# Another explicit order of all engines' calls in a two-layer adaLN, attention and mixture kernel on eight cores

## The chip, the cores and the metric

One Trainium2 chip, 8 cores, each with its own 16 of the 128 batches of 32 tokens, so 512 tokens of width 128 a core. The cores exchange nothing. The metric is the device time of one execution in microseconds (us), that of the slowest core, as a median of runs.

## The reference

Two layers on x of shape (128, 32, 128), with a condition vector of 64 per batch. Each layer is an attention part and a feed-forward part, each fed by a conditioned map of x, and each added to x:

```python
x = x + L0_attn(L0_cond(x, cond))      # adapter with gamma, beta from cond; then
                                       # layer norm, 16 heads of 64, rotary, softmax, output projection
x = x + L0_ffn(L0_cond2(x, cond))      # style-modulated linear; then 8 experts of 256 (top 2) and a shared one
x = x + L1_attn(L1_cond(x, cond))      # modulated linear, attention over the 16 heads of each token,
                                       # modulated linear; then a linear recurrence over 32 steps with
                                       # an 8x8 system solved for each token and head, gate, norm, output
x = x + L1_ffn(L1_cond2(x, cond))      # linear with weights generated from cond; then
                                       # RMS norm and 8 experts of 256 (top 2), and the input once more
```

All tensors are float32.

## The kernel before

A core holds its 512 tokens as 4 tiles of 128 for the first attention, and as 2 chunks of 256 for everything behind it (c = 0 and 1). All weights are loaded at the start, by DMAs on SP's queue; they have landed by some 47 us. Every step of an engine is a small Python function that waits on semaphores for what it reads and for the buffers that it overwrites, issues its instructions and signals. The order of an engine's queue is the order in which these functions are called, written out by hand in a long list at the end of `tensor`, `scalar`, `gpsimd` and `vector`. An engine takes its list strictly in order: a call that waits holds up all behind it.

**First attention, tile t.** On TensorE `a_queries(t)`, `a_keys(t)`, `a_values(t)` project (line 263), `a_qkT(t, i)` transposes the rotated queries (i = 0) or keys (i = 1; line 297), `a_scores` (line 310), `a_pv` (probabilities times values, line 320) and `a_y` (output projection, line 329). On VectorE `a_rope(t, i, step)` rotates with the steps c (a multiply by the cosines, line 427), s1 and s2 (line 436) and a (the sum, line 432, of which POOL does three eighths in its own `a_rope(t, i)`, line 397); `a_max`, `a_sub`, `a_total`, `a_over` are the softmax, `a_probsT` the transposition in blocks of 32 (line 511), `a_x1` the residual. ScalarE copies out of PSUM (`a_qT`, `a_kT` in two halves at line 366, `a_v`, `a_oT`), and takes the exponential `a_exp`. POOL also has `a_rstd`, `a_xb` (the output bias) and `a_probs`. The adapter for tokens 256 to 511 (`a_gate(1)`, `a_ups(1, i)`, `a_res(1)`, `a_stats`, `a_norm`, `a_turn`) lies between these. The queries live in PSUM banks 0 and 1, the keys in 2 and 3, and a projection of the next tile waits until ScalarE has copied the last one's transposes.

**Set-up.** `gates`, `sums`, `squared_weights`, `styles`, `demodulations`, `key_demodulation` and `key_demodulation_rows` make the styles and demodulations from the condition; `softplus_in`, `softplus`, `softplus_out` a vector of the recurrence; `generated_weights` those of the last conditioned map.

**Experts.** Half an expert on one chunk is a unit. `unit_up(u)` is two matmuls (lines 875 and 876) into one of three PSUM banks, `unit_silu(u)` on ScalarE and `unit_mul(u)` on VectorE (line 1931) take it out, `unit_down(u)` (line 896) projects back, and `unit_up(u + 3)` waits for `unit_mul(u)`. `expert_scale` (ScalarE) weighs an expert's result, and `expert_add` (POOL) or `unit_sum` (TensorE, line 905) adds it up. Units 0 to 17 are chunk 0 of the first mixture, 18 to 35 chunk 1, 36 to 51 chunk 0 of the second mixture and 52 to 67 chunk 1. `f_x1T`, `f_xm`, `f_y`, `f_yT`, `f_r0`, `f_logits`, `f_e0` and `f_weights` prepare the first mixture and its router.

**Second layer.** `k_...(c, ...)` is the attention over heads (products of 128x1152 at line 2079, `k_exp`, `k_weighted`, `k_mix` on TensorE at line 1000). `m_...(c, ...)` is the recurrence: states on TensorE (`m_states`, line 1080), copied by ScalarE (`m_keep`) into 8x8 systems, which VectorE eliminates for all tokens and heads at once (`m_diagonal` at line 2223, `m_pivot`, `m_column`, `m_products`, `m_differences`, `m_back`, `m_out_of_above`); then `m_query_rows`, `m_queries`, `m_key_query`, `m_decayed`, `m_outputs`, and `m_gate` (result: og). `s_...(c)` is the norm of that, the output projection, the generated map and the second router: `s_norm...`, `s_ogT`, `s_x3T`, `s_t`, `s_z`, `s_squares` (line 2349), POOL's `s_rz`, `s_zn`, `s_znT`, `s_r1`, `s_logits`, `s_weights`. `s_early(c)` (lines 1129 and 1130) starts its sums. The second mixture's units of a chunk wait for that chunk's `s_znT`.

## Time and profile before

| | |
|---|---|
| median of 3 runs | 314.08 us (311.88 to 315.5) |
| profiled execution | 314.52 us, span of its slowest core (core 6) 312.9 us |
| busy on core 6 | TensorE 259.2, VectorE 195.4, ScalarE 119.9, POOL 47.9 us |
| instructions on core 6 | TensorE 2635, VectorE 475, ScalarE 281, POOL 64 |

The profile is that of the slowest core. Times in its rows are from the start of its span. PE is TensorE, DVE VectorE, ACT ScalarE. A row of a timeline has the start, the length, the engine, the line of the kernel, the operation, output and inputs with the shape of one, and how many are merged; in brackets how long the engine idled before it and who released it.

### The profile page before, as it was taken

How to read it: one execution, taken by the hardware profiler on the slowest of the kernel's cores; microseconds unless marked ns; L12 is line 12 of the kernel's file. 1: busy time of each engine (PE TensorE's matmuls, PEld its weight loads, DVE VectorE, ACT ScalarE, POOL GpSimd, SP SyncE). 2: the span in 40 equal slices, each digit the busy share in tenths (PEclk: the TensorE clock that was granted, in tenths of full speed). 3: DMA queues.
4: the chain of work that ended last, by engine and by line, in shares of the span. 5: the costliest groups of instructions: out<-in, count | busy, mean ns of one | idle time of the engine just before them, and what ended most of it. 6: DMA issues, size and time to landing. Idle time of an engine off the chain costs nothing.

```text
span 312.9 us, 7543 instructions; the slowest of 8 cores (300.4 to 312.9 us)
## 1 busy us (share of the span) xinstructions
PE 259.2 (83%) x2635; PEld 204.5 (65%) x2635; DVE 195.4 (62%) x475; ACT 119.9 (38%) x281; POOL 47.9 (15%) x64
## 2 busy tenths in 40 slices
PE   3699687998799999999998810777879499999994
PEld 2435445486689897888986700764565387779894
DVE  0238889796463254398647998977646887433431
ACT  2012453326232447369245421005132135535853
POOL 7124351131010211121302000000000100000122
PEclk9999999788668888888888855587566579999999
DMA  6999950000000000400000000000000000000000
GB/s 159 299 351 298 251 185 3 1 2 3 2 0 0 2 0 3 64 0 2 0 2 4 4 0 0 1 2 2 3 4 2 0 1 3 2 0 3 0 18 19
DMA packets 7777, 13.28 MB, mean 42 GB/s; under 512 B 4039, under 2 KB 6637, under 8 KB 6973
## 3 DMA queue, kind: packets, MB, share of 16 engines
q1 hardware_dynamic: 7741, 12.81, 14.0%
q8 instruction: 22, 0.36, 0.5%
q14 instruction: 14, 0.11, 0.1%
HBM read 12.29 MB, written 0.51 MB: 41 GB/s over the span
## 4 chain that ended last, share of the span: by engine, by line
PE 64%; DVE 15%; issue 11%; ACT 5%; POOL 2%; DMA 1%; DVEq 1%; POOLq 0%; ACTq 0%
PE ps L875 9%; PE ps L876 9%; PE ps L896 9%; PE ps L1000 6%; PE ps L263 5%; PE ps L1080 3%; PE ps L329 2%; PE ps L320 2%; PE ps L297 2%; ACT shared L1442 2%; DVE shared L511 1%; PE ps L1023 1%; PE ps L916 1%; DVE shared L436 1%; DVE shared L2264 1%
## 5 line engine op out<-in xcount | busy, mean ns | idle before, releaser
L1931 DVE TENSOR_TENSOR p_hid<-p_sil,ps 128x256 f32<-128x256 f32 x68 | 27.8, 418 | 31.9 <-ACT p_sil L1442 24.4
L1442 ACT ACTIVATE p_sil<-ps 128x256 f32<-128x256 f32 x68 | 25.3, 385 | 32.2 <-PE ps L876 28.1
L1000 PE MATMUL ps<-w_ident,shared 128*128 128x128 f32 x128 | 19.5, 328 | 16.7 <-DVE shared L2120 16.7
L1000 PEld LDWEIGHTS ps<-w_ident,shared 128*128 128x128 f32 x128 | 19.2, 243 | 16.9 <-issue 16.9
L1442 ACT ACTIVATE p_scaled<-ps,p_cw 128x128 f32<-128x128 f32 x68 | 21.2, 365 | 18.0 <-PE ps L896 15.0
L263 PE MATMUL ps<-shared 128*128 128x512 f32 x48 | 26.5, 690 | 1.5 <-ACT shared L359 0.8
L875 PE MATMUL ps<-p_yT,w_w 128*128 128x256 f32 x72 | 25.7, 444 | 0.0
L876 PE MATMUL ps<-p_yT,w_w 128*128 128x256 f32 x72 | 25.5, 442 | 0.0
L896 PEld LDWEIGHTS ps<-w_w,p_hid 128*128 128x128 f32 x144 | 22.5, 223 | 2.6 <-issue 1.2
L896 PE MATMUL ps<-w_w,p_hid 128*128 128x128 f32 x144 | 23.5, 310 | 0.2 <-DVE p_hid L1931 0.2
L875 PE MATMUL ps<-p_xnT,w_w_up 128*128 128x256 f32 x64 | 20.6, 406 | 0.0
L1857 POOL TENSOR_TENSOR p_res<-p_res,p_scaled 128x256 f32<-128x256 f32 x16 | 13.2, 826 | 47.5 <-ACT p_scaled L1442 47.0
L876 PE MATMUL ps<-p_xnT,w_w_up 128*128 128x256 f32 x64 | 20.0, 395 | 0.0
L1869 POOL TENSOR_TENSOR p_rz<-p_ms,p_half 128x2 f32<-128x2 f32 x2 | 1.6, 822 | 112.5 <-DVE p_ms L2354 112.5
L876 PEld LDWEIGHTS ps<-p_yT,w_w 128*128 128x128 f32 x72 | 16.1, 224 | 2.9
L896 PE MATMUL ps<-w_w_dn,p_hid 128*128 128x128 f32 x128 | 18.0, 280 | 0.0
L263 PEld LDWEIGHTS ps<-shared 128*128 128x128 f32 x48 | 9.6, 217 | 12.8 <-issue 12.7
L896 PEld LDWEIGHTS ps<-w_w_dn,p_hid 128*128 128x128 f32 x128 | 16.5, 191 | 2.2 <-issue 1.4
L1442 ACT ACT_TABLE_LOAD x11 | 14.1, 1283 | 8.1 <-DVE shared L2098 4.8
L1442 ACT ACTIVATE shared<-shared 128x256 f32<-128x256 f32 (+3 forms) x25 | 8.5, 377 | 19.6 <-DVE shared L2192 6.2
L875 PEld LDWEIGHTS ps<-p_yT,w_w 128*128 128x128 f32 x72 | 14.2, 222 | 2.2 <-issue 0.9
L1442 ACT ACTIVATE shared<-ps 128x256 f32<-128x256 f32 (+4 forms) x26 | 9.1, 381 | 15.1 <-PE ps L1080 5.2
(247 smaller groups left out, 488.8 us busy)
## 6 DMA issues: line engine op xcount, KB each, us to landing
w_w<-w SPq DMA_DIRECT2D x1, 2304.0 KB
w_w_up<-w_up SPq DMA_DIRECT2D x1, 2048.0 KB
shared<-w_qkv SPq DMA_DIRECT2D x1, 1536.0 KB, 8.6
late<-early_rows SPq DMA_DIRECT2D x1, 1183.0 KB, 11.0
w_w<-w SPq DMA_DIRECT2D x1, 1152.0 KB
w_w_dn<-w_dn SPq DMA_DIRECT2D x1, 1024.0 KB
shared<-w_out SPq DMA_DIRECT2D x1, 512.0 KB, 10.3
shared<-x SPq DMA_DIRECT2D x1, 256.0 KB, 12.0
```

Source lines behind the costliest of these rows:

```text
L263: last = nc.tensor.matmul(bank[:, j * 512:(j + 1) * 512], xnT[:, tile, :], w_qkv[:, part * INNER + j * 512:part * INNER + (j + 1) * 512], ...
L297: last = nc.tensor.transpose(PROJECTED[i][:, p * P:(p + 1) * P], rot[:, i, p * P:(p + 1) * P], ident[:])
L320: last = nc.tensor.matmul(psZ[h % 2 * HD:(h % 2 + 1) * HD, h // 2 * P:(h // 2 + 1) * P], v[:, t % 2, h * HD:(h + 1) * HD], pbd[:, h, :], s ...
L329: last = nc.tensor.matmul(psS[:, 0:P], oT[:, p, :], w_out[:, p, :], start=(p == 0), stop=(p == PAIRS - 1))
L875: nc.tensor.matmul(bank[:, 0:CH], wa, x_in, start=True, stop=True)
L876: nc.tensor.matmul(bank[:, CH:2 * CH], wb, x_in, start=True, stop=True).then_inc(up, 1)
L896: last = nc.tensor.matmul(ps[:, bank, n * P:(n + 1) * P], tile_(hid[:, u % RING, :], n), weights, start=(which == 0 and n == 0), stop=(whi ...
L1000: last = nc.tensor.matmul(tile_(M_BANK[c][0], n), weighted[:, at:at + D], ident[:], start=(o == 0), stop=(o == H1 - 1))
L1080: last = nc.tensor.matmul(state[rows_, h, 0:KK], span[c][rows_, n, head, :], U_[c][rows_, n, :, head], start=True, stop=True)
L1442: return nc.scalar.activation(out_, in_, func, **kw)
L1857: tt(total, before, scaled[:, at % 2, :], ALU.add).then_inc(acc, 1)
L1931: tt(hid[:, u % RING, :], sil[:, u % RING, :], UP_BANK[u % RING][:, CH:2 * CH], ALU.mult).then_inc(mul, 1)
```

## The change

No call is added or taken away and no function is changed; only the order of the calls in the four lists. The core of the difference, in the order TensorE, ScalarE, POOL, VectorE:

```diff
@@ TensorE, attention
-        a_queries(0)
+        a_keys(0)
         a_down(1)
-        a_keys(0)
         a_values(0)
         a_fold(1)
+        a_queries(0)
+        a_up(1)
+        a_qkT(0, 1)
+        a_values(1)
+        a_sum(1)
+        a_keys(1)
         a_qkT(0, 0)
-        a_up(1)
         a_queries(1)
-        a_qkT(0, 1)
-        a_sum(1)
+        a_turn(1, 0)
         a_scores(0)
-        a_keys(1)
-        a_turn(1, 0)
         a_turn(1, 1)
...
         a_pv(0)
+        a_qkT(2, 1)
+        a_y(0)
+        a_values(2)
         a_qkT(2, 0)
-        sums()
-        a_qkT(2, 1)
+        a_keys(3)
         a_queries(3)
-        a_values(2)
-        a_keys(3)
-        a_y(0)
...
@@ TensorE, chunk 0 scores
         unit_down(28)
+        unit_down(29)
         k_mix(0, 0, 0)
-        unit_down(29)
         k_mix(0, 0, 1)
         k_mix(0, 1, 0)
         k_mix(0, 1, 1)
-        unit_up(32)
+        unit_up(33)
         k_y(0)
...
@@ TensorE, from chunk 0's outputs to the second mixture
         m_forgets(1, 1)
+        s_early(0)
         m_states(1, 0, 0)
         m_states(1, 0, 1)
         m_states(1, 1, 0)
+        s_ogT(0)
         m_states(1, 1, 1)
-        s_early(0)
-        s_ogT(0)
-        m_keys(1)
-        m_gate_rank(1)
         s_x3T(0)
         s_t(0)
         s_z(0)
         s_znT(0)
         s_r1(0)
-        m_gate(1)
         unit_up(36)
+        m_keys(1)
         unit_up(37)
         unit_up(38)
+        unit_down(36)
         unit_up(39)
-        unit_down(36)
+        unit_up(40)
+        m_gate_rank(1)
         unit_down(37)
-        unit_up(40)
+        m_gate(1)
...
@@ ScalarE, first units
         a_exp(3)
-        a_oT(2)
-        softplus()
-        f_e0(0)
         unit_silu(0)
         unit_silu(1)
         unit_silu(2)
-        a_oT(3)
+        f_e0(0)
         unit_silu(3)
         unit_silu(4)
         unit_silu(5)
+        a_oT(3)
+        unit_silu(6)
         expert_scale(0)
         expert_scale(1)
-        unit_silu(6)
+        softplus()
         unit_silu(7)
...
@@ ScalarE, chunk 0 scores
+        k_scores(0, 1)
+        unit_silu(29)
         k_exp(0, 0)
-        unit_silu(28)
-        unit_silu(29)
         expert_scale(12)
-        unit_silu(30)
         k_exp(0, 1)
...
@@ POOL
-        setup()
         a_rstd(0, 0)
         a_rstd(0, 1)
+        a_rope(0, 1)
+        a_rope(0, 0)
+        a_rstd(1, 0)
+        setup()
+        a_rstd(1, 1)
         a_xb(0)
         a_xb(1)
         a_xb(2)
...
@@ VectorE, attention
         a_norm(0, 1)
-        a_rope(0, 0, "c")
-        a_rope(0, 0, "s1")
-        a_rope(0, 0, "s2")
-        a_rope(0, 0, "a")
         a_gate(1)
         a_rope(0, 1, "c")
         a_rope(0, 1, "s1")
         a_rope(0, 1, "s2")
         a_rope(0, 1, "a")
+        a_rope(0, 0, "c")
+        a_rope(0, 0, "s1")
         a_ups(1, 0)
         a_res(1)
         a_ups(1, 1)
...
         a_total(0)
+        demodulations()
         a_over(0)
...
@@ VectorE, chunk 0 scores
         k_max(0, 1)
+        unit_mul(27)
+        unit_mul(28)
+        unit_mul(29)
         k_sub(0, 1)
...
@@ VectorE, chunk 1's keys and chunk 0's norm
         m_key(1)
-        m_decayed(0, 1)
-        m_span(1, 0)
+        m_gate(0)
         m_beta_key(1)
         m_added(1, 0)
-        m_added(1, 1)
-        m_gate(0)
-        m_query(1)
-        m_span(1, 1)
         s_norm(0)
         s_norm_mean(0)
         s_norm_guess(0)
+        m_span(1, 1)
         s_norm_step(0, "w0")
+        m_added(1, 1)
...
@@ VectorE, chunk 1's elimination
         m_differences(1, 0, 0, 1)
+        s_squares(0)
         m_pivot(1, 1)
+        s_mean_eps(0)
         m_differences(1, 0, 1)
         m_column(1, 1)
-        s_squares(0)
         m_products(1, 1)
-        s_mean_eps(0)
         m_differences(1, 1, 0, 1)
+        s_logits(0)
         m_pivot(1, 2)
...
```

## Rows read from the trace of the kernel before

**Rows 1.** Spans and mean granted TensorE clock of two of the cores.
```profile
core 2: 303.2 us, clock 0.891
core 6: 312.9 us, clock 0.826
```

**Rows 2.** Busy time by stretch, core 6: engines, granted clock, DMA.
```profile
46.00:86.00 40.00, 34.40 (x395) 25.30 (x395) 30.64 (x60) 15.14 (x19) 6.92 (x6) 0.83 0.01 2
86.00:113.00 27.00, 27.00 (x159) 24.31 (x159) 11.19 (x32) 9.90 (x24) 3.94 (x5) 0.77 0.00 1
...
131.00:160.00 29.00, 29.00 (x168) 26.35 (x167) 21.67 (x36) 16.25 (x40) 5.96 (x6) 0.81 0.01 2
...
265.00:309.00 44.00, 42.63 (x377) 36.40 (x375) 16.86 (x51) 24.43 (x66) 5.23 (x8) 1.00 0.02 4
```

**Rows 3.** Timeline of TensorE, core 6, attention and first expert.
```profile
17.12 3.75 PE L263 MATMUL ps<-shared 128*128 128x512 f32 x4
...
46.04 1.96 PE L263 MATMUL ps<-shared 128*128 128x512 f32 x4 [0.75 <-ACT shared L366]
...
49.31 1.97 PE L320 MATMUL ps<-shared 128*64 128x128 f32 x32 [0.28 <-DVE shared L511]
51.21 1.09 PE L297 MATMUL ps<-shared 128*128 128x128 f32 x8
...
55.89 7.01 PE L263 MATMUL ps<-shared 128*128 128x512 f32 x12
...
79.61 3.62 PE L320 MATMUL ps<-shared 128*64 128x128 f32 x32
...
86.05 0.88 PE L875 MATMUL ps<-p_yT,w_w 128*128 128x256 f32 x2
```

**Rows 4.** Timeline of VectorE, core 6, from 46 to 59 us.
```profile
46.20 2.85 DVE L511 STREAM_TRANSPOSE shared<-shared 32x512 f32<-32x512 f32 x4
49.08 1.23 DVE L427 TENSOR_TENSOR shared<-ps,shared 128x1024 f32<-128x1024 f32 x1
50.22 0.68 DVE L436 TENSOR_TENSOR shared<-ps,shared 128x512 f32<-128x512 f32 x1
...
54.02 0.81 DVE L432 TENSOR_TENSOR shared<-shared 128x640 f32<-128x640 f32 x1
...
55.58 0.20 DVE L1971 TENSOR_SCALAR p_dem<-ps 128x48 f32<-128x48 f32 x1
...
58.06 0.21 DVE L1952 SCALAR_TENSOR_TENSOR p_demod<-p_newton,p_demod 128x48 f32<-128x48 f32 x1
```

**Rows 5.** Timeline of ScalarE, core 6: copies of values and keys, a table load.
```profile
45.81 1.02 ACT L372 ACTIVATE shared<-ps 128x1024 f32<-128x1024 f32 x1
...
56.24 2.06 ACT L366 ACTIVATE shared<-ps 64x1024 f32<-64x1024 f32 x2 [1.36 <-PE ps L297]
...
118.43 1.28 ACT L1442 ACT_TABLE_LOAD   x1
119.72 0.22 ACT L1442 ACTIVATE p_ex<-p_s 128x16 f32<-128x16 f32 x1
```

**Rows 6.** Timeline of POOL, core 6: its part of a rotation.
```profile
66.47 1.68 POOL L397 TENSOR_TENSOR shared<-shared 128x384 f32<-128x384 f32 x1 [6.73 <-DVE shared L436]
```

**Rows 7.** Timeline of VectorE, core 6: chunk 1's diagonal, chunk 0's squares.
```profile
234.79 0.58 DVE L2223 TENSOR_TENSOR shared<-shared,p_lam 128x256 f32<-128x256 f32 x1 [3.05 <-ACT shared L1442]
...
242.64 0.42 DVE L2349 TENSOR_REDUCE p_ms<-shared 128x2 f32<-128x256 f32 x1 [2.31 <-ACT shared L1442]
```

**Rows 8.** Timeline of TensorE, core 6: s_early, transposes, first units of either chunk.
```profile
233.96 1.19 PE L1129 MATMUL ps<-p_x2T,w_ident 128*128 128x256 f32 x2
...
236.06 1.11 PE L916 MATMUL ps<-w_ident,shared 128*128 128x128 f32 x4
...
249.74 1.22 PE L875 MATMUL ps<-p_xnT,w_w_up 128*128 128x256 f32 x2
...
286.97 0.68 PE L875 MATMUL ps<-p_xnT,w_w_up 128*128 128x256 f32 x2
```

More of the change, by code:

```diff
@@ L1365, in tensor @@
         unit_up(43)
-        unit_sum(18)
+        unit_up(44)
         unit_down(40)
         unit_down(41)
-        unit_up(44)
+        unit_sum(18)
         unit_sum(19)
+        unit_up(45)
+        unit_down(42)
+        unit_down(43)
+        unit_up(46)
         unit_sum(20)
-        unit_down(42)
-        unit_up(45)
+        unit_sum(21)
         m_queries(1)
-        unit_up(46)
         unit_up(47)
+        unit_down(44)
+        unit_down(45)
         m_key_query(1)
-        unit_down(43)
+        unit_up(48)
         m_outputs(1, 0)
         m_outputs(1, 1)
-        unit_down(44)
-        unit_down(45)
-        unit_up(48)
+        unit_down(46)
         unit_up(49)
+        s_early(1)
         unit_up(50)
-        s_early(1)
-        unit_down(46)
+        unit_up(51)
+        unit_sum(22)
         s_ogT(1)
@@ L1686, in scalar @@
         unit_silu(11)
+        unit_silu(12)
         expert_scale(3)
         expert_scale(4)
-        unit_silu(12)
         unit_silu(13)
+        unit_silu(14)
         expert_scale(5)
-        unit_silu(14)
         f_e0(1)
+        expert_scale(6)
         unit_silu(15)
-        expert_scale(6)
+        generated_weights()
         unit_silu(16)
         unit_silu(17)
-        generated_weights()
         expert_scale(7)
@@ L1763, in scalar @@
         m_keep(1, 0, 1)
+        s_ogT(0)
         m_keep(1, 1, 0)
         m_keep(1, 1, 1)
-        s_ogT(0)
-        m_keys(1)
-        m_gate_rank(1)
         s_x3T(0)
@@ L1776, in scalar @@
         unit_silu(37)
+        m_keys(1)
         unit_silu(38)
+        unit_silu(39)
+        m_gate_rank(1)
+        unit_silu(40)
+        expert_scale(18)
+        unit_silu(41)
         m_gate(1)
-        unit_silu(39)
-        expert_scale(18)
-        unit_silu(40)
-        unit_silu(41)
         unit_silu(42)
+        unit_silu(43)
         expert_scale(19)
-        unit_silu(43)
         expert_scale(20)
+        expert_scale(21)
+        unit_silu(44)
         m_query_rows(1)
-        unit_silu(44)
         unit_silu(45)
+        unit_silu(46)
         m_queries(1)
-        unit_silu(46)
+        expert_scale(22)
         unit_silu(47)
-        expert_scale(21)
+        unit_silu(48)
         s_square(1)
-        expert_scale(22)
-        unit_silu(48)
+        s_ogT(1)
+        expert_scale(23)
+        s_x3T(1)
         unit_silu(49)
-        s_ogT(1)
         unit_silu(50)
-        s_x3T(1)
-        expert_scale(23)
         s_t(1)
@@ L1805, in scalar @@
         expert_scale(24)
+        unit_silu(51)
         s_zn(1)
-        unit_silu(51)
         s_znT(1)
+        unit_silu(52)
         expert_scale(25)
-        unit_silu(52)
         unit_silu(53)
         unit_silu(54)
+        s_e1(1)
         unit_silu(55)
-        s_e1(1)
         unit_silu(56)
@@ L1824, in scalar @@
         unit_silu(61)
-        unit_silu(62)
         expert_scale(29)
         expert_scale(30)
+        unit_silu(62)
         unit_silu(63)
@@ L2416, in vector @@
         a_rope(1, 1, "s2")
+        a_norm(1, 1)
+        a_rope(1, 1, "a")
+        a_rope(1, 0, "c")
+        a_max(0)
+        a_sub(0)
+        styles()
+        a_rope(1, 0, "s1")
+        a_rope(1, 0, "s2")
+        a_rope(1, 0, "a")
         a_total(0)
+        demodulations()
         a_over(0)
-        a_rope(1, 1, "a")
+        a_rope(2, 1, "c")
+        a_rope(2, 1, "s1")
+        a_probsT(0)
+        a_rope(2, 1, "s2")
+        a_rope(2, 1, "a")
+        a_max(1)
+        a_sub(1)
         a_rope(2, 0, "c")
@@ L2423, in vector @@
         a_rope(2, 0, "a")
-        a_probsT(0)
-        a_rope(2, 1, "c")
-        a_rope(2, 1, "s1")
-        squared_weights()
-        a_rope(2, 1, "s2")
-        a_max(1)
-        styles()
-        a_sub(1)
-        a_rope(2, 1, "a")
         a_total(1)
-        demodulations()
         a_over(1)
-        a_rope(3, 0, "c")
+        a_x1(0)
         a_probsT(1)
@@ L2685, in vector @@
         m_column(1, 4)
-        s_weights(0, "ranks")
+        unit_mul(38)
         m_products(1, 4)
         m_differences(1, 4, 0, 1)
-        unit_mul(36)
+        unit_mul(39)
+        s_weights(0, "kept")
         m_pivot(1, 5)
+        s_weights(0, "sum")
         m_differences(1, 4, 1)
         m_column(1, 5)
-        unit_mul(37)
+        s_weights(0, "over")
         m_products(1, 5)
-        s_weights(0, "kept")
+        s_weights(0, "weights")
         m_differences(1, 5)
-        unit_mul(38)
         m_pivot(1, 6)
-        s_weights(0, "sum")
+        unit_mul(40)
         m_column(1, 6)
-        unit_mul(39)
         m_products(1, 6)
-        s_weights(0, "over")
         m_differences(1, 6)
-        s_weights(0, "weights")
         m_pivot(1, 7)
+        unit_mul(41)
         m_rhs(1)
         m_back(1, 7)
-        unit_mul(40)
         m_out_of_above(1, 7)
-        unit_mul(41)
         m_back(1, 6)
+        unit_mul(42)
         m_out_of_above(1, 6)
```

298 lines of the change are left out of this document (145 added, 153 removed).

## The prediction, made before the changed kernel ran

> **What bounds the kernel now.** I read the spans of the eight cores first [rows 1]. The time is that of the slowest core, core 6: 312.9 us of 314.52 for this execution, so 1.6 us lie around it; the median of the three runs is 314.08. Two dies run the same program, and die 1 is some 10 us longer at a lower granted clock. Then the busy time by stretch on core 6 [rows 2]: from 46 to 86 us, the attention half, TensorE works 34.4 of 40 us and VectorE 30.6, so neither is full and both wait for each other. From 86 to 113 and from 131 to 160 TensorE has no gap (27.0 of 27, 29.0 of 29), and from 265 to 309 hardly one (42.6 of 44). An order can win in the first kind of stretch. In the second it can only avoid making a gap. Last I read the waits of the stretch between, where chunk 1's elimination begins [rows 7, 8].
>
> **Attention, where the order changes most.** Before, each tile's queries come first and its keys second, on every engine. After, the keys come first; the values are projected as early as their buffer allows; the first output projection moves up before the values of tile 2; the squared weights, styles and demodulations go to VectorE earlier; POOL's four fills and the bias additions move from the front of its queue to its idle time. The number of instructions is the same, so the term is what the waits shrink by. I walk the new order by hand, engine by engine, with durations of this execution. A rotation of one operand on VectorE is a 1.23 multiply, two halves of 0.68 and an addition of 0.81, some 3.3 us with its waits; a transposition group is 2.85; the demodulations run from 55.58 to 58.27, 2.7 us [rows 4]. A maximum or subtraction has the 128x512 size of a half and is taken as 0.68. ScalarE's copies take 1.02 and the two of the keys 2.06 [rows 5]; POOL's three eighths of a rotation 1.68 [rows 6]. On TensorE a projection is 1.96, eight transposes 1.09, a product with the values 1.97, and it begins some 0.26 after VectorE's end [rows 3, 4].
>
> The first projection ends at 20.87 [rows 3]; before it is the queries, after it is the keys, with no change in time. After:
> - The gate of the second half goes first on VectorE (to 22.4), and the key rotation of tile 0 ends at 25.7. TensorE fills this with values and queries, to 26.1. The query rotation, with the adapter's steps between its parts, ends at 32.1.
> - Queries of tile 1 wait for ScalarE's copy and end at 36.7; scores of tile 0 end at 38.0.
> - VectorE then runs nearly without a gap: key rotation of tile 1 to 37.0, its query rotation to 43.2 (maximum, subtraction and styles inside), total 43.8, demodulations 46.4, reciprocal 46.6. POOL's probabilities of tile 0 wait for that reciprocal, behind 2.7 us of demodulations.
> - Transposed probabilities of tile 0 at 51.2, so the product with values runs 51.4 to 53.4 and the first output projection 54.8 to 56.5. The exponential of tile 1 stands behind the 2.06 of the key copies on ScalarE, so its total ends at 58.3 and tile 1's transposed probabilities at 62.8.
> - The last query rotation ends at 71.4. The transpose of x1 waits behind the values of tile 3 and ends at 73.1, its scaling at 73.6, tile 2's transposed probabilities at 76.4, yT at 77.7. The product with the values runs 76.7 to 78.6, and the first expert matmul starts at 78.6.
>
> Before, that matmul starts at 86.05 [rows 3]; the work left then is the same but for the small router product. So the walk gives 7.5 us earlier. It leaves out the clock. Three projections took 7.01 us in the row at 55.89, where three at 1.96 are 5.9, and the product with values at 79.61 took 3.62 for 1.97: at 1.2 GHz a matmul costs twice. These two pieces are 2.8 us. If they come back at new places on the path and some handoffs are longer than my 0.26, of which some ten matter (another 1.2), 3.5 are left. I take **6.0 us, of 3.5 to 7.5**: nearer the walk, since the new order leaves TensorE fewer stops between 62 and 78.
>
> **ScalarE's tables.** The row at 118.43 shows a load of 1.28 before an exponential that starts at 119.72 [rows 5]. Exponential and SiLU alternate at more places than before: f_e0(0) stands between unit_silu(2) and (3), and softplus between (6) and (7). That is four loads more between 78 and 95, 5.1 us of ScalarE. The two exponentials k_exp(0, 0) and (0, 1) now have only a scaling between them: two loads less, 2.6. ScalarE is busy 9.9 of 27 us there [rows 2], and TensorE holds two output projections, a product with values and three banks of expert work to go on with. Bounds: 2.6 won, if only the removed ones lay on the path, to 5.1 lost, if all four new ones do. I take **0.8 lost**, nearest to the covered case. This also holds what the chunk-0 scores cost by standing behind three more multiplications (27 to 29) and one more unit.
>
> By the Trainium skill (ScalarE: Activation LUTs, section What ACT_TABLE_LOAD costs) every switch is 1283 ns plus a drain of some 1380, in all 2.66 us; the four would then be 10.6 us, which speaks against this change. The row shows the exponential 1.29 after the load began, with no drain between, so it agrees with the first figure only and the sum goes by the row.
>
> **Chunk 1's elimination and the second mixture.** Now VectorE waits 3.05 us for ScalarE's last state copy before the diagonal at 234.79, and 2.31 for the squares at 242.64 [rows 7]. After, m_gate(0) goes ahead of the last key steps, so og is 2.0 us earlier. s_early(0) stands ahead of chunk 1's states and s_ogT(0) inside them. s_early is what runs from 233.96 to 236.06, 2.1 us, and s_ogT half of the 1.1 group at 236.06 [rows 8]. The diagonal, which waits for the states, comes (2.1 + 0.5 - 2.0) = 0.6 later. The other side: m_keys(1), m_gate_rank(1) and m_gate(1) leave the path of chunk 0's output, so its squares come some 3 us earlier and the 2.31 wait goes. What is late next is the router product r1(0): VectorE reaches s_logits(0) two pivots earlier in its list, and waits about 0.9 for it. Sum for chunk 1's elimination: +0.6 - 2.3 + 0.9 = **0.8 won**. The first matmul of the second mixture, at 249.74 now [rows 8], comes some 4 to 5 us earlier in this stretch, but that isn't the gain at the end: the row at 286.97 is the first expert of chunk 1, behind chunk 1's whole chain, and from there to the end nothing changes. Bounds: 2.5 won if chunk 1's chain is filled better throughout; 1.5 lost if the early experts' multiplications get into it.
>
> **Sum.** -6.0 + 0.8 - 0.8 = -6.0 us on 314.52, so 308.5 for such an execution; with the 0.44 by which the median is lower, **308.0**. A difference within 1% (3.1 us) is about what can't be told from no change here.
>
> **Rivals.**
> - *Most of it is paid back* (0.2): the attention term is at its lower bound, since TensorE meets new gaps (49.6 to 51.4, 45.3 to 46.7 in my walk) and runs the next matmuls at 1.2 GHz, and one pair of table loads, 2.6, is bare. -3.5 + 2.6 - 0.8: 312.4. For it: both slow pieces of [rows 3] stand behind such gaps.
> - *Tables with drain* (0.03), by the page's rule: four switches of 2.66 on ScalarE, as long as half an expert group, twice stop the three banks; 1.38 more each, 5.5 in all, on the forecast's 308.0 gives 313.5. The row at 119.72 speaks against it.
> - *Slower: the clock of die 1 in the second mixture* (0.1). The stretch 131 to 160 was granted 0.81 and 265 to 309 was granted 1.00 [rows 2]. Only there does the whole tail stand on TensorE. If the new order, with chunk 0's experts earlier and packed against chunk 1's matmuls, has core 6 granted 0.81 there too, 59 us of matmul work become longer by 0.23 each, 13.9; with -6.0 that is 322. It decides once 26 us of that tail are so granted. Against it: the grant was 1.00 over this tail with TensorE already 97% busy.
> - *No effect* (0.07): the new order waits for the same last operands, VectorE's sum in the attention (30.6 of 40 busy) being the bound. 314.
> - *More than forecast* (0.08): core 2's span was 303.2 at 0.891 [rows 1]; if die 1 is granted as much, the time is 303.2 + 1.6 - 6.0 = 298.8.
>
> **How the numbers follow.** The forecast has the remaining 0.52; alone it spans 304.5 (-7.5, -2.6 and -2.5 don't come together; I take -9.5) to 311.5. The range goes from 302.5 to 314: it leaves out the clock's two cases, 0.18 together. Faster by over 1% is under 310.9: most of the forecast, the higher case, and a third of the first rival, 0.67. Within 1%: the rest of the forecast and of the first rival, the page's case, no effect, 0.22. Slower by over 1%: 0.11.
>
> **What would show it.** In the changed profile: the first expert matmul (line 875) at 79 to 82 us, not 86; thirteen table loads on ScalarE after the first, where eleven are now, with silu after f_e0(0) some 2.8 us behind the one before it and TensorE not idle for it; the diagonal's wait at about 3 us but the wait of the squares gone; the first expert of the second mixture earlier than the first of chunk 1 by some 41 us instead of 37. The forecast is wrong if the first expert starts after 83, if TensorE has a gap of over 2 us in the 15 us behind it, or if the last 45 us of TensorE's work are granted less than 1.00.

## The result and the profile after

| | before | after |
|---|---|---|
| median | 314.46 us of 4 (311.88 to 315.5) | 296.64 us of 4 (296.31 to 298.11) |
| ratio | | 0.944 [0.939, 0.950] |
| profiled execution, span of the slowest core | 314.52, 312.9 us (core 6) | 296.55, 295.0 us (core 7) |
| median span and clock of die 0 | 301.4 us at 0.898 | 293.8 us at 0.908 |
| median span and clock of die 1 | 312.4 us at 0.823 | 294.6 us at 0.917 |

I had said 308.0, of 302.5 to 314.0. It is 17.8 us faster, not 6. The last two rows say where to look first: on die 0 the new order is worth 7.6 us, near the forecast; the other 10 are a lower granted clock that the old kernel had on die 1 and the new one has on neither. The old kernel's executions come at two levels, 303 to 307 us and 310 to 328, the upper ones with some cores granted 0.81 for a long stretch, and all four in this comparison were, by their times, of the upper level, so that 0.944 sets a disturbed old kernel against an undisturbed new one. On another chip, where 10 of 11 executions of the old kernel were of the lower level, the same two kernels measured 0.976 [0.971, 0.981] (run e19 below). That is the order's effect at equal clock: 2.4%.

Granted clock and spans of the two dies, before and then after:

```profile
die 0 (median of its cores): 301.4 us, clock 0.898
die 1 (median of its cores): 312.4 us, clock 0.823
```
```profile
core 2: 294.3 us, clock 0.901
core 7: 295.0 us, clock 0.915
die 0 (median of its cores): 293.8 us, clock 0.908
die 1 (median of its cores): 294.6 us, clock 0.917
```

Busy time by stretch on core 7 after (TensorE, its weight loads, VectorE, ScalarE, POOL; granted clock; DMA). These answer to [rows 2], where the clock column had 0.83, 0.77, 0.81 and 1.00:

```profile
46.00:86.00 40.00, 34.03 (x410) 25.47 (x409) 31.09 (x54) 16.65 (x19) 10.09 (x8) 0.94 0.01 3
86.00:113.00 27.00, 26.36 (x201) 23.35 (x200) 14.47 (x45) 18.09 (x41) 5.98 (x8) 1.00 0.00 1
131.00:160.00 29.00, 25.09 (x343) 21.62 (x342) 22.50 (x49) 14.02 (x37) 4.98 (x6) 1.00 0.01 2
265.00:295.00 30.00, 25.03 (x148) 21.87 (x146) 8.95 (x28) 16.12 (x44) 6.24 (x9) 0.97 0.03 10
```

TensorE is nearly as full as before in the second stretch (26.4 of 27 us, 27.0 before), but granted 1.00, the full 2.4 GHz. In the third it now has 4 us to spare: less matmul time, and the first mixture ends earlier. Where the extra time of die 1 arose before is seen by setting core 2 against core 6 of the old kernel in the same stretches; first core 2, then core 6:

```profile
64.50:76.00 11.50, 9.88 (x145) 8.07 (x144) 8.99 (x16) 5.67 (x8) 3.70 (x3) 1.00 0.01 4
92.00:160.00 68.00, 64.19 (x615) 56.61 (x612) 40.94 (x99) 38.45 (x99) 12.58 (x16) 1.00 0.06 9
```
```profile
64.50:76.00 11.50, 11.23 (x142) 9.23 (x141) 8.78 (x16) 4.88 (x6) 3.73 (x3) 0.81 0.02 4
92.00:160.00 68.00, 67.68 (x396) 59.58 (x394) 36.72 (x82) 33.96 (x84) 12.50 (x15) 0.81 0.05 8
```

Core 6 is full at 0.81 where core 2 at 1.00 is not, and by 160 us it has got less far (396 matmuls to 615, most of the difference the small ones that follow the experts). Its first expert matmul was only 0.45 us later than core 2's (86.05 and 85.60), its first k_mix 6.1 us later.

**The first mixture's start, after.** TensorE's timeline on core 7, answering to the last rows of [rows 3]:

```profile
80.05 1.10 PE L310 MATMUL ps<-shared 128*32 128x64 f32 x64 [1.16 <-ACT shared L359]
81.19 1.97 PE L320 MATMUL ps<-shared 128*64 128x128 f32 x32
83.09 0.70 PE L875 MATMUL ps<-p_yT,w_w 128*128 128x256 f32 x2
...
90.99 1.97 PE L320 MATMUL ps<-shared 128*64 128x128 f32 x32 [0.64 <-DVE shared L511]
```

The product with the values takes 1.97 again (3.62 before), and the longest gap from the first expert matmul to 100 us is 0.64. ScalarE on core 2 over the same time:

```profile
83.56 0.94 ACT L1442 ACTIVATE p_sil<-ps 128x256 f32<-128x256 f32 x3
85.24 1.28 ACT L1442 ACT_TABLE_LOAD   x1 [0.75 <-DVE p_s L2041]
86.53 0.21 ACT L1442 ACTIVATE p_ex<-p_s 128x16 f32<-128x16 f32 x1
86.76 1.28 ACT L1442 ACT_TABLE_LOAD   x1
88.06 0.66 ACT L1442 ACTIVATE p_sil<-ps 128x256 f32<-128x256 f32 x2
```

Thirteen table loads after the first, as forecast; each costs ScalarE 1.3 us, with no drain between load and function. In the 15 us behind the first expert TensorE has no gap over 0.64 for them.

### The profile page after: what moved, and what is told of

It reads as the page before. It is cut to its first block, busy times and chain, and to the rows that moved or that the text cites. A ratio compares the mean times of both kernels' runs of the same rounds, so it can differ in the third digit from the quotient of the medians.

```text
span 295.0 us, 7545 instructions; the slowest of 8 cores (292.7 to 295.0 us)
## 1 busy us (share of the span) xinstructions
PE 238.2 (81%) x2635; PEld 187.5 (64%) x2635; DVE 192.0 (65%) x475; ACT 119.7 (41%) x283; POOL 49.2 (17%) x64
## 4 chain that ended last, share of the span: by engine, by line
PE 49%; DVE 23%; issue 15%; ACT 6%; POOL 2%; DMA 1%; DVEq 1%; ACTq 0%; POOLq 0%
PE ps L875 8%; PE ps L896 8%; PE ps L876 7%; PE ps L263 4%; PE ps L1080 3%; DVE shared L511 2%; DVE shared L2264 2%; PE ps L297 2%; PE ps L329 2%; ACT shared L1442 2%; DVE p_hid L1931 1%; DVE late L2278 1%; PE ps L916 1%; PE ps L320 1%; DVE shared L2120 1%
## 5 line engine op out<-in xcount | busy, mean ns | idle before, releaser
L1442 ACT ACTIVATE p_sil<-ps 128x256 f32<-128x256 f32 x68 | 24.7, 385 | 22.4 <-PE ps L876 20.3
L263 PE MATMUL ps<-shared 128*128 128x512 f32 x48 | 27.1, 695 | 2.8 <-ACT shared L359 2.8
L1000 PE MATMUL ps<-w_ident,shared 128*128 128x128 f32 x128 | 17.2, 299 | 13.1 <-DVE shared L2120 13.1
L1000 PEld LDWEIGHTS ps<-w_ident,shared 128*128 128x128 f32 x128 | 16.6, 213 | 13.8 <-issue 13.6
L875 PE MATMUL ps<-p_yT,w_w 128*128 128x256 f32 x72 | 22.1, 389 | 1.0 <-DVE p_hid L1931 1.0
L876 PE MATMUL ps<-p_yT,w_w 128*128 128x256 f32 x72 | 21.4, 379 | 0.0
L896 PEld LDWEIGHTS ps<-w_w,p_hid 128*128 128x128 f32 x144 | 18.7, 191 | 2.2 <-issue 1.4
L896 PE MATMUL ps<-w_w,p_hid 128*128 128x128 f32 x144 | 19.4, 276 | 0.8 <-DVE p_hid L1931 0.8
L397 POOL TENSOR_TENSOR shared<-shared 128x384 f32<-128x384 f32 x8 | 12.5, 1560 | 33.9 <-DVE shared L436 33.9
L876 PEld LDWEIGHTS ps<-p_yT,w_w 128*128 128x128 f32 x72 | 13.7, 190 | 1.9
```

The costliest lines, as they stand in the source:

```text
L263: last = nc.tensor.matmul(bank[:, j * 512:(j + 1) * 512], xnT[:, tile, :], w_qkv[:, part * INNER + j * 512:part * INNER + (j + 1) * 512], ...
L397: nc.gpsimd.tensor_tensor(rot[:, i, POOL_ROPE], rc[:, i, POOL_ROPE], rs[:, i, POOL_ROPE], ALU.add).then_inc(r_pool[i]("a"), 1)
L875: nc.tensor.matmul(bank[:, 0:CH], wa, x_in, start=True, stop=True)
L876: nc.tensor.matmul(bank[:, CH:2 * CH], wb, x_in, start=True, stop=True).then_inc(up, 1)
L896: last = nc.tensor.matmul(ps[:, bank, n * P:(n + 1) * P], tile_(hid[:, u % RING, :], n), weights, start=(which == 0 and n == 0), stop=(whi ...
L1000: last = nc.tensor.matmul(tile_(M_BANK[c][0], n), weighted[:, at:at + D], ident[:], start=(o == 0), stop=(o == H1 - 1))
```

## The experiments

All kernels are the old or the new one with calls of the four lists in another place, so each computes the reference. I read three marks on every core: the first expert matmul (line 875), the first k_mix (line 1000) and the end. Cores granted 0.81 are left out of the means. "At 0.81" counts executions in which two or more cores have a mean granted clock under 0.85; in all others every core has 0.877 or more, and in every trace that has such cores their clock column shows 0.81. All executions at 0.81 take over 309 us, but the time alone doesn't decide it: e16 and e17 have three executions of 309 to 312 us with every core undisturbed.

| mean over undisturbed cores, us | first expert | to first k_mix | to the end |
|---|---|---|---|
| old kernel (4 cores) | 84.0 | 55.5 | 162.2 |
| new kernel (24 cores, 3 traces) | 81.0 | 54.7 | 158.5 |
| e1 attention new | 84.3 | 56.0 | 161.6 |
| e2 attention old, the rest new | 86.2 | 59.0 | 158.5 |
| e3 new until chunk 0's states | 81.3 | 54.7 | 162.2 |
| e4 new from chunk 0's states | 82.8 | 55.2 | 157.7 |
| e5 new until chunk 0's elimination is done | 81.3 | 54.6 | 160.0 |
| e6 and e13 new until chunk 1's elimination | 81.1 | 54.7 | 156.8 |

The row of the old kernel rests on four cores of one execution and is some 1 us long: the undisturbed executions of e19 give a mean span over all eight cores of 300.7 us for the old kernel and 294.4 for the new one. e4 has the old order up to chunk 0's states, and its first two columns are a second sample of the old kernel.

**e1 to e4, the change cut in two.** Each takes one list until a point where both orders have called the same functions, and the other from there:

```diff
@@ e1, TensorE: new order until here, old order behind it (e2: the other way round)
         unit_up(2)
         a_y(2)
@@ e3, TensorE: new until here, old behind it (e4: the other way round)
         m_forgets(0, 1)
```

> New order up to the attention's last tile (TensorE up to a_y(2), VectorE up to a_over(2), ScalarE up to a_exp(3), all of GpSimd), old order from there. Two questions: what the attention's order is worth at equal clock, and whether it is what keeps die 1 from the granted 0.81. Read from the two traces on core 2, first expert matmul 85.60 before and 80.48 after: 5.1 us. Theory 'attention order sets die 1's clock': both dies granted about 0.90, spans of both near 301.4 - 5.1 = 296.3, time 298 to 300. Theory 'the clock is the mixture's order or chance': die 1 granted about 0.82 from 64 us on and 9 to 10 us longer, time 308 to 311. My forecast's attention term, 6.0 at unchanged clock, says 308.5.

Measured: 304.92 us (304.29 to 305.96, 10 executions), against the old kernel's lower level on that chip 1.003 [1.001, 1.006]. No execution at 0.81, where the old kernel beside it had 7 of 14. The 298 to 300 expected for that case missed: at equal clock the attention's order alone gains nothing. Its last tile needs the new order of the steps behind it, as VectorE on core 2 shows:

```profile
73.81 0.92 DVE L1980 SCALAR_TENSOR_TENSOR p_ltmp<-w_rows 128x128 f32<-128x128 f32 x1
74.66 1.06 DVE L1981 TENSOR_SCALAR w_wo<-w_wo,w_vecs 128x128 f32<-128x128 f32 x1
...
75.84 2.85 DVE L511 STREAM_TRANSPOSE shared<-shared 32x512 f32<-32x512 f32 x4
78.72 0.42 DVE L1996 TENSOR_TENSOR p_xm<-ps,p_style 128x256 f32<-128x256 f32 x1
```

softplus_in (1.9 us) and the transposition stand ahead of f_xm(0), which the first expert waits for; the new order has both behind it. On all eight cores TensorE is also granted 1.2 GHz for 3.4 us at about 70 us, as on 8 of the new kernel's 24.

> The complement: old order up to the same point, new order from there (tables, chunk 0's recurrence, chunk 1's elimination, second mixture). Theory 'attention order sets die 1's clock': die 1 granted 0.81 from 64 us through the first mixture, 9 us longer than die 0; die 0's spans 301.4 - 2.5 = 299, time 310 to 312. Theory 'the mixture's order sets it': both dies alike, time 300 to 302. My forecast's terms for this part, +0.8 for the tables and -0.8 for chunk 1's elimination, say no change: 314.

Measured: 306.44 and 306.89 us, three others at 316.6 to 317.1; ratio at the lower level 1.009 [1.005, 1.013]. Both levels are some 5 us above those expected. On all eight cores TensorE is granted 1.2 GHz for 6.8 to 8.5 us in all between 84 and 95 us, and from first expert to k_mix it takes 59.0 us. The parts don't add up: the same middle part is 3.6 us faster than the old one behind the new attention and 7 slower behind the old one (e3 against e1; e2 against e4).

> New order through the first mixture up to chunk 0's states (TensorE up to m_forgets(0, 1), VectorE up to m_query(0)), old order from there. Against the run with only the attention new it prices the first mixture's order with its four table loads; my forecast said 0.8 lost, the two traces on core 2 (k_mix(0) 1.2 us closer to the first expert matmul than before, diagonal(0) 0.3 closer) say 0.3 won to the diagonal. Theory 'attention order sets the clock': both dies near 0.90, time 298 to 300. Otherwise die 1 at 0.82 and 308 to 311.

Measured: 301.31 us (300.97 to 301.95), 0.991 [0.988, 0.995], none at 0.81; 1.3 us above the range expected for that.

> Old order up to chunk 0's states, new order from there. It prices the recurrence part alone. My forecast: -0.8 (chunk 1's elimination). The two traces on core 2: from diagonal(0) to diagonal(1) 52.93 before and 49.03 after, 3.9 us, and from there to the end 0.3 given back, so 3.6. Theory 'attention order sets die 1's clock': die 1 at 0.82, time 314.5 - 3.6 = 311, die 0's spans near 298. If the clock hangs on anything behind chunk 0's states, both dies are alike and the time is near 301.

Measured: 298.38 to 300.18 us in four executions, 310.3 and 311.4 in two; 0.985 [0.981, 0.989]. The two are at 0.81, so neither theory about the clock holds for every execution. Most of the gain at equal clock, 4.7 us (means of 304.2 and 299.5), stands behind chunk 0's states, where my forecast had 0.8.

**e5, e6, e13 and e12: the recurrence cut again.**

```diff
@@ e5, VectorE: new until here, old behind it
         m_rhs(0)
         k_xo(1)
         m_back(0, 7)
@@ e6 and e13, VectorE: new until here, old behind it (TensorE: until m_states(1, 1, 1))
         s_normalize(0)
         m_query(1)
```

> New order until the end of chunk 0's forward elimination (VectorE up to m_back(0, 7), TensorE up to k_y(1), ScalarE up to k_y2T(1)), old order from there. With the kernel that was new until chunk 0's states (301.3) and the next one it cuts the 4 us that the traces place behind chunk 0's states. Read from the traces on core 2 the last k_mix of chunk 1 comes 3.0 us closer to diagonal(0): if the interleaving of the key convolution with the elimination is the gain, 298.3; if the gain is further on (keys and gate of chunk 1, chunk 1's elimination, second mixture), 301. My forecast had no term for this place.

Measured: 299.73 us (298.8 to 300.48), between the two times expected. From the first k_mix to the end 160.0 instead of e3's 162.2: **2.2 us** for interleaving chunk 1's head attention more finely with chunk 0's elimination. VectorE on core 2, old and then new kernel:

```profile
186.37 0.24 DVE L2107 RECIPROCAL shared<-shared 128x16 f32<-128x16 f32 x1
187.06 0.43 DVE L2111 TENSOR_TENSOR shared<-shared 128x256 f32<-128x256 f32 x1 [0.46 <-DVE shared L2107]
```
```profile
176.48 0.25 DVE L2107 RECIPROCAL shared<-shared 128x16 f32<-128x16 f32 x1
176.74 1.03 DVE L2264 TENSOR_TENSOR shared<-late 128x192 f32<-128x192 f32 x3
177.69 0.35 DVE L2278 TENSOR_TENSOR late<-late,shared 128x192 f32<-128x192 f32 x1
177.96 0.42 DVE L2111 TENSOR_TENSOR shared<-shared 128x256 f32<-128x256 f32 x1
```

A step that needs the result of the step ahead of it waits 0.17 to 0.46 us for it; with a step of the other chain between, it doesn't. Chunk 0's elimination, from diagonal to right-hand sides, takes 23.8 us instead of 25.8. On core 2 VectorE's waits in it go from 2.08 us in 14 places to 0.98 in 8; the rest is mostly a step (line 2094) that now stands ahead of it, and the time up to the diagonal grows by 0.5. The other 0.9 of the 2.2 comes later: chunk 1's elimination waits 2.1 us for the squares instead of 3.0.

> New order until the start of chunk 1's elimination (VectorE up to m_query(1), TensorE up to the states of chunk 1 with s_early and s_ogT inside them), old order from there. If the forecast's price for s_early and s_ogT ahead of the states is right, it is 0.6 longer than the kernel before it by that term; the traces say the diagonal of chunk 1 comes another 0.9 earlier there. 297.4 if the traces' split holds, 299 if my forecast's does. What is left to the new kernel's 296.6 is the order in chunk 1's elimination and the second mixture (forecast: 1.4 won).

Measured: 295.73 us (295.09 to 296.89), the fastest of all, and below both times expected. The block ahead of chunk 1's diagonal is worth **3.2 us** (160.0 to 156.8), the last part **costs 1.7** (156.8 to 158.5). The squares on VectorE, core 2, first e5, then e6:

```profile
224.46 0.42 DVE L2349 TENSOR_REDUCE p_ms<-shared 128x2 f32<-128x256 f32 x1 [2.11 <-ACT shared L1442]
```
```profile
222.24 0.41 DVE L2349 TENSOR_REDUCE p_ms<-shared 128x2 f32<-128x256 f32 x1
```

Chips differ, so e6's kernel and the new one were set side by side:

> The kernel that is new up to chunk 1's elimination and old from there, again, on the same chip as the new one: it measured 295.7. In its trace chunk 1's elimination takes 21.4 us from diagonal to right-hand sides, in the new kernel's 22.4, because two more expert multiplications and 0.6 us of waits for SiLU stand among its steps there. If that is the price, it beats the new kernel by 1 us (0.997); if the 0.9 between them was the difference between two chips, it is 1.000.

> The new kernel itself, unchanged, on the chip of the three others, so that they can be compared with it: 296.6 as measured, and no execution with a die at 0.81.

Measured: e13 295.43, 295.65, 297.18 and 297.52 us, and two executions at 309.1 and 312.3; e12 297.75 us (296.92 to 298.44), none longer. Against the old kernel, at 0.81 in all 11 of its executions there, 0.942 [0.935, 0.950] and 0.946 [0.943, 0.950]. Without the two, which are at 0.81, e13 is 1.3 us faster in the mean (1 expected). The ranges overlap, but the mean span over all eight cores is apart by as much: 293.0 and 294.2. VectorE from chunk 1's diagonal to its right-hand sides, e13 on core 4, then e12 on core 2:

```profile
218.19 0.60 DVE L2223 TENSOR_TENSOR shared<-shared,p_lam 128x256 f32<-128x256 f32 x1 [3.59 <-ACT shared L1442]
...
234.82 0.42 DVE L1931 TENSOR_TENSOR p_hid<-p_sil,ps 128x256 f32<-128x256 f32 x1 [0.52 <-ACT p_sil L1442]
...
239.60 0.43 DVE L2287 TENSOR_TENSOR shared<-shared 128x256 f32<-128x256 f32 x1
```
```profile
218.41 0.59 DVE L2223 TENSOR_TENSOR shared<-shared,p_lam 128x256 f32<-128x256 f32 x1 [3.62 <-ACT shared L1442]
222.53 0.42 DVE L2349 TENSOR_REDUCE p_ms<-shared 128x2 f32<-128x256 f32 x1 [0.44 <-ACT shared L1442]
...
227.69 0.17 DVE L2361 TENSOR_REDUCE p_m<-ps 128x2 f32<-128x16 f32 x1 [0.97 <-PE ps L1173]
...
236.44 0.42 DVE L1931 TENSOR_TENSOR p_hid<-p_sil,ps 128x256 f32<-128x256 f32 x1 [0.28 <-ACT p_sil L1442]
...
240.90 0.42 DVE L1931 TENSOR_TENSOR p_hid<-p_sil,ps 128x256 f32<-128x256 f32 x1 [0.24 <-ACT p_sil L1442]
241.23 0.42 DVE L2287 TENSOR_TENSOR shared<-shared 128x256 f32<-128x256 f32 x1
```

21.4 against 22.8 us: the new order has six expert multiplications in there, not four, and its waits for squares, router product and SiLUs add up to 2.2 us, where e13's for router product and SiLU add up to 1.2. All eight cores of e13 take 21.4, those of e12 21.6 to 23.1, 22.7 in the mean. What the early second mixture costs chunk 1's chain is the bound that I had named and not taken.

**e11, the table loads.**

```diff
@@ ScalarE, from the new kernel
         f_e0(0)
+        softplus()
         unit_silu(3)
@@ VectorE
+        softplus_in()
         f_logits(0)
```

> The new kernel with softplus directly behind f_e0(0) on ScalarE (and its first half on VectorE ahead of f_logits(0)), so two of the table loads in the first mixture go: eleven after the first instead of thirteen. My forecast priced the four new loads and two removed ones at 0.8 lost; if that is right this one gains about 0.4, and up to 2.6 if a pair of loads is bare. The rival, from the new kernel's trace (TensorE has no gap over 0.63 us from 80 to 112 us, and 54.7 us lie between first expert and first k_mix as in the old kernel's 54.9): the loads are hidden, no change within 0.5 us of the new kernel run beside it. By the Trainium skill (ScalarE: Activation LUTs, section What ACT_TABLE_LOAD costs) the two would be 5.3 us of ScalarE's time.

Measured: 298.42, 298.46 and 298.8 us (a fourth at 318.6) against 297.75: no gain, 0.8 slower, which neither expectation had. From first expert to k_mix it takes 55.1 us, 0.4 longer. TensorE on core 7:

```profile
89.14 1.97 PE L320 MATMUL ps<-shared 128*64 128x128 f32 x32 [1.03 <-DVE shared L511]
```

This is the wait that is 0.64 in the new kernel. It ends with VectorE's transposition, which now stands behind softplus_in. So the two removed loads bring nothing, and the call that was moved along with them costs the 0.4.

**e7, e9, e10, e14 to e18: what brings the 0.81.**

```diff
@@ e7 and e18, TensorE, from the old kernel
+        a_values(2)
         a_qkT(2, 0)
         sums()
         a_qkT(2, 1)
         a_queries(3)
-        a_values(2)
@@ e10, TensorE, from the old kernel
         a_queries(3)
+        a_y(0)
         a_values(2)
         a_keys(3)
-        a_y(0)
@@ e14, TensorE, from the old kernel
+        a_y(0)
         sums()
...
-        a_y(0)
@@ e9, TensorE, from the new kernel
-        a_values(2)
         a_qkT(2, 0)
+        a_values(2)
         a_keys(3)
@@ e15, TensorE, from the new kernel
         a_qkT(2, 1)
+        a_qkT(2, 0)
         a_y(0)
         a_values(2)
-        a_qkT(2, 0)
@@ e16, TensorE: new until here, old behind it (e17: the other way round until a_y(2), then old)
         a_keys(3)
         a_queries(3)
```

> The old kernel with one call moved: on TensorE the value projection of tile 2 goes from between the queries and the keys of tile 3 to ahead of the transposes qkT(2, 0), so the three projections in a row (55.97 to 62.8 us on core 2) become one and two. Theory 'this block in a row is what brings die 1 (or both) to the granted 0.81 from 64 us': no execution of it is at 0.81, all are near 303 to 304. Theory 'the clock level is met by chance in any order' or 'it needs another part of the old attention order': between a third and two thirds of its executions are 10 us or more longer (the old order had 7 of 14, the two other kernels with the old attention order 5 of 11, the kernels with the new one 0 of 22). Among undisturbed executions I expect the time of the old kernel, 304.0, within 1 us: the projection fills TensorE's idle time from 52.4 to 55, but VectorE sets the pace there.

> The new kernel with the same call moved the other way: the value projection of tile 2 goes from ahead of qkT(2, 0) to ahead of the keys of tile 3, so values, keys and queries are one block of three projections at about 59 to 64 us. Theory 'the block of three sets off the 0.81': some executions are 10 us longer, with a die granted 0.81 from about 64 us on. Theory 'another property of the old order': none is. Among undisturbed executions 296.6 to 298.5: values(2) was filling a wait for VectorE, and ScalarE's copy of them comes 1.5 us later.

Measured: e7 307.46 us (306.48 to 307.85), 0 of 6 at 0.81, the old kernel 11 of 11. e9 298.57 us (297.61 to 299.67), 0 of 6. e7 looked like a cause found, though it was 3.5 us slower than expected; e9 shows that a block of three alone does not bring the 0.81.

> The old kernel, where the first output projection a_y(0) (1.95 us of matmuls in the same unbroken stretch) changes places with the value and key projections of tile 3: queries, y(0), values, keys. The same work in the same stretch behind the same wait for the sums, as densely packed, but the three projections no longer stand side by side. Theory 'three projections side by side' (the old kernel at 0.81 in 11 of 11 executions, with values(2) taken out of the block 0 of 6): no execution at 0.81, 304 to 307. Theory 'an unbroken 12 us of matmuls behind idle time': as often at 0.81 as the old kernel beside it, 313 to 315.

Measured: 314.43 to 329.69 us, 6 of 6 at 0.81, all eight cores in the traced one. Side by side or not makes no difference.

> The old kernel with the first output projection a_y(0) moved ahead of the sums, into TensorE's idle time from 52.4 to 55 us; the three projections of tile 3 stay side by side and the unbroken stretch behind them stays. What is taken away is the idle time ahead, so that TensorE should not be granted 1.2 GHz there and then go to 2.4 GHz in the middle of the stretch (58 to 60 us on seven of eight cores of the old kernel). Theory 'the change from 1.2 to 2.4 GHz within an unbroken stretch, on the cores of a die together': no execution with a die at 0.81, 303 to 306. Theory 'the dense block itself, with or without the idle time': as often at 0.81 as the old kernel beside it, 313 to 316.

> The converse in the new kernel: the transposes qkT(2, 0) go ahead of y(0) and values(2), so TensorE waits some 3.5 us for VectorE there (from about 55.6 us) and then has y(0), values(2), keys(3), queries(3), scores(2) and a product with values in one stretch, as the old order has. Theory 'idle time, then an unbroken stretch': granted 1.2 GHz from about 58 us and, in some or most of the executions, a die at 0.81 from about 66 us on, 306 to 310. Theory 'something else of the old attention order': no execution at 0.81, 297 to 299.5 (the new kernel 297.75 on another chip, 296.6 on the first).

Measured: e14 had 5 of 7 at 0.81 (its two others 304.77 and 306.15 us), the old kernel beside it 8 of 11; the idle time ahead is not the cause. e15 300.9 us, 1.4 above the time expected, 0 of 6, though its TensorE is granted 1.2 GHz at 60 us on all eight cores and 2.4 GHz from 62 to 65 us on, behind some 3.5 us of idle time. Both theories with the change of clock inside the block fall.

> The attention cut in two: new order up to about 60 us (TensorE up to queries(3), VectorE up to total(1), ScalarE up to v(2), GpSimd's whole attention), old order from there to the end. Asked: which half of the attention's order brings the 0.81. In the old kernel it begins at 63.5 us. Theory 'the first half does it': no execution with a die at 0.81, 303 to 306. Theory 'the second half or chance': executions at 313 to 316 as in the old kernel beside it.

> The complement: old order up to the same point, the second half of the attention new, the rest old. Theory 'the first half does it': as often at 0.81 as the old kernel beside it. Theory 'the second half': none, 302 to 305.

> The old kernel with only the value projection of tile 2 moved ahead of qkT(2, 0), again, on another chip: the first time 0 of 6 executions were at 0.81 where the old kernel was in 11 of 11. If the moved call is the cause, again none (306.5 to 308); if that was the chip's chance, some are 313 or more.

Measured on one chip, where the old kernel had 10 of 11 at 0.81: e16 5 of 7, e17 7 of 8, e18 6 of 6. The undisturbed ones are far above the expected 302 to 306: 311.42 and 312.37 us in e16, 308.79 in e17. So e7's edit was not the cure, and neither half of the attention's order is. The traces show something else; stretches on e17's core 0 and core 2, and on e16's core 4 and core 6:

```profile
30.00:50.00 20.00, 17.38 (x144) 10.08 (x145) 15.85 (x26) 7.58 (x9) 6.84 (x8) 0.81 0.74 215
```
```profile
30.00:50.00 20.00, 15.67 (x207) 10.10 (x206) 17.55 (x28) 7.58 (x9) 6.83 (x8) 1.00 0.76 208
```
```profile
100.00:120.00 20.00, 20.00 (x126) 18.45 (x125) 7.40 (x22) 10.90 (x27) 4.35 (x6) 1.00 0.01 2
130.00:160.00 30.00, 30.00 (x290) 27.17 (x288) 21.65 (x37) 16.18 (x39) 5.96 (x6) 0.81 0.01 1
250.00:287.00 37.00, 36.64 (x297) 30.35 (x297) 19.81 (x70) 15.43 (x42) 0.70 (x1) 0.79 0.01 2
287.00:309.00 22.00, 22.00 (x130) 19.91 (x130) 8.13 (x25) 13.82 (x36) 3.62 (x5) 1.00 0.03 8
```
```profile
100.00:120.00 20.00, 20.00 (x126) 18.44 (x125) 7.50 (x22) 11.12 (x28) 4.36 (x6) 1.00 0.01 2
130.00:160.00 30.00, 27.94 (x301) 25.07 (x300) 23.15 (x42) 18.10 (x46) 6.05 (x7) 1.00 0.01 1
250.00:287.00 37.00, 35.83 (x335) 30.53 (x335) 19.42 (x67) 18.05 (x50) 0.70 (x1) 1.00 0.01 2
```

The 0.81 begins near 26, near 64 or near 126 us, and on pairs: cores 0 and 1 alone in e17, 4 and 5 alone in e16, six cores and later the last pair in e18. It belongs to no single call. It can also stand in the second mixture, as my rival "Slower" had it: on e16's cores 4 and 5 from 253 to 287 us (the 0.79 above has 3 us at 1.2 GHz in it) and on e18's cores 0 and 1 from 247 to 284.

> The new kernel once more, on whatever chip comes, with five rounds beside the old one. So far the kernels with the whole new attention order had 3 executions 10 us or more longer of 58, those with the old one or parts of it most of theirs, and no single call explains it: the 0.81 began at 27, 64 or 127 us, on two, four or six cores. Theory 'the order of the attention as a whole makes it rare': at most one of its executions is longer, while the old kernel has several. Theory 'the chips decided': the two kernels have it equally often on this chip.

Measured: 297.87 us (296.37 to 298.74), 0 of 6; the old kernel 303.14 to 306.59 in ten, 327.62 in one; 0.976 [0.971, 0.981]. With only one longer execution of the old kernel, this chip does not tell the two theories apart. (Before it, such kernels had 3 of 54, not 58.)

Counted over all chips on which a kernel with the whole new attention (e9 and e15 among them) ran: such kernels had 3 of 60 executions at 0.81, the old one 42 of 62 (the four beside the result counted by their times); chip by chip 0 of 4, 0 of 14, 0 of 14, 3 of 16, 0 of 6 and 0 of 6 against 4 of 4, 7 of 14, 11 of 11, 11 of 11, 8 of 11 and 1 of 11. That the 0.81 is rarer with the new order on the chips where both ran is shown by the counts. How far this carries is not: e7 and e18 are one kernel, with 0 of 6 on one chip and 6 of 6 on another, and no kernel with the whole new attention ran on the chip of e16 to e18. Why it is rarer is open: each property tried alone (block, neighbours, idle time ahead, either half of the attention) fails to explain it.

## Why the prediction was wrong

The step that failed is the choice of the clock. I kept die 1's 0.81 as a given of the kernel and took 6.0 off it; that both dies would be granted as much stood there as the rival "More than forecast", 298.8, with 0.08. It came out that way, at 296.6: by the counts above the 0.81 went with the order, and what in the order does it stays open. The range left it out on purpose, and [rows 1] had the warning: two dies with one program, 9.7 us apart. By the Trainium skill (TensorE: Matmul & The Clock Gate, section Seeing it yourself) a peak-current limiter takes a whole die to 13/16 of the clock once a third core of it runs dense matmuls, and holds it while the load lasts. The level agrees (0.81 in the rows). The rest does not: two cores of a die had it while their neighbours stood at 1.00 (e17, e16), on the old kernel's tail all eight cores are busy at 1.00 (core 6 in [rows 2]), and e16's core 4 went back to 1.00 at 287 us with TensorE busy for 22.0 of the next 22 us.

At equal clock my sum said -6.0 and the kernels say -7.4 (means of the undisturbed executions of e19, 305.1 and 297.7), or -6.3 as the mean of all eight cores (300.7 to 294.4). That is close by luck, as errors of the terms cancel:

- **Attention, -6.0 forecast.** Measured -3.0 by the table, -1.8 against the old attention in e4 (82.8); -2.1 between cores without a stretch at 1.2 GHz from 68 us to the first expert (82.4 and 80.3). 8 of the new kernel's 24 cores have one, 3 of the old one's 4 and 2 of e4's 8, too few to say that the new order has fewer. The term was mis-sized because I took my walk, all at full clock, from 86.05 on core 6, which had slow clock in it: the old attention's first expert comes at 82.3 on core 1 of the same execution and at 82.25 to 82.55 on six cores of e4, 3.6 us ahead of my base. And the walk was 1.7 us short (78.6 against 80.3). On core 6, the nearest to it with 79.98, the first product with the values starts at 51.5, where I had it (51.4), but tile 1's transposed probabilities end at 63.8 instead of 62.8, behind 1.54 us of waiting for POOL (the row below this list). Even my lower bound, 3.5, was too high. On core 7 the first expert is at 83.09, just past the 83 that I had named as the sign of a wrong forecast.
- **Tables, +0.8 forecast.** Thirteen loads came and cost nothing: -0.2 at full clock from first expert to k_mix (54.9 and 54.7), no gap over 0.64 us where the new ones are, and taking two out gained nothing (e11). The other 0.6 of the table's 55.5 is a stretch at 1.2 GHz right behind the first expert on two of the old kernel's four cores (56.0 and 56.1), which the new one has on none.
- **Chunk 1's elimination and the second mixture, -0.8 forecast.** Measured -3.7 from the first k_mix on, in three pieces: -2.2 where chunk 1's head attention goes between chunk 0's pivots, for which I had no term at all; -3.2 in the block ahead of chunk 1's diagonal, where the wait for the squares did go (2.1 us in e5, none in e6; the term of 2.3 was right) but the diagonal came 1 us earlier instead of 0.6 later; +1.7 behind it, where the early units get into the chain. The second mixture's start was right: 40.7 us ahead of chunk 1's first expert on core 2 (forecast 41; 37 before).
- **The rivals.** "Most of it is paid back" and "Tables with drain" did not come. In the new kernel's traces the clock in the second mixture did not fall to 0.81: it was 1.00 on core 7 until 290 us and lower only in the last 5. That e16 and e18 had it there shows that the rival was a real one; its 59 us at 0.23 each are 13.6, not 13.9. Nor did the drain of "Tables with drain" (the Trainium skill, ScalarE: Activation LUTs, section What ACT_TABLE_LOAD costs) show: the exponential starts 1.29 us after its load began.

VectorE on core 6 of the new kernel, the transposition of tile 1's probabilities:

```profile
60.93 2.86 DVE L511 STREAM_TRANSPOSE shared<-shared 32x512 f32<-32x512 f32 x4 [1.54 <-POOL shared L417]
```

## What to carry to other kernels

Before a sum is made, ask of each row at which granted clock it was taken, and take the base from a core that had what the walk assumes. Where two dies run one program at different clocks, the difference is a property of the execution: it comes and goes between executions of one kernel and from chip to chip, and it belongs into the range with the weight of the executions that show it. Fine interleaving of two dependent chains on one engine pays in each dependent step (0.17 to 0.46 us here), which a walk by busy time alone doesn't see.

## What the runs showed of the hardware

- The granted 0.81 falls on pairs of cores (in e17's trace on 0 and 1 alone, in e16's on 4 and 5 alone), starts at different times in one execution (e18: near 26 us on six cores, near 125 on the other two), can end while TensorE stays busy (e16's core 4 at 287 us), and differs by chip: the old kernel had it in 1 of 11 executions on one and in 11 of 11 on two others.
- A stretch at 1.2 GHz between 68 us and the first expert moves that matmul by about 2 us (new attention: 79.5 to 81.1 without one, 81.7 to 83.2 with one; new kernel's cores 2 and 4, whose second product with the values starts at 65.1 and 65.0: 80.48 and 82.19); stretches before 50 us, while VectorE sets the pace, by nothing: e5's core 1 had them and its core 2 none, first expert at 80.14 and 80.06.
